# State-space layers beside mixture-of-experts matmuls: an out projection with standing weights, ten pair additions, and a new order of work on TensorE and ScalarE

## The edit

In every iteration the out projection is made in two pieces. `project` has the weights `wo` stationary and the gated output `yg` moving, which leaves the result with channels on the partitions; ScalarE copies it to SBUF (`place_delta`); `turn_back` adds it, transposed by products with the identity, to the residual's product. Before, each 128x128 block of `yg` was stationary and `wo` moved. `psW` has one use more for it in an iteration.

`PAIRED` grows from eight to ten steps: in those GpSimd adds two products, and TensorE has one sum of 512 columns in place of two.

The order changes. On TensorE `x0` of a group stands at step 14 two iterations ahead (`AHEAD` 2), where it stood at step 0 one iteration ahead; `x1`, `z0`, `z1`, `bcdt` and the transposes stand one or two steps sooner, `dt0` stays and `dt1` is one step later. Except in steps 7, 14 and 15 (`SUM_FIRST`) the sums come behind the experts' products, the pre-work and the skip product of their step; before, they came first, except in step 0. On ScalarE some pieces change their step, and the copy of the first half's sums comes ahead of softplus. The experts' tables are shifted by up to three steps.

```diff
 PRE = ("x0", "x1", "z0", "z1", "bcdt", "dt0", "dt1")
-PE_AT = {0: ["x0"], 1: ["x1"], 2: ["z0", "z1"], 5: ["bcdt"], 6: ["dt0", "dt1"], 8: ["out"], 13: ["transposes"]}
-ACT_AT = {1: ["params", "dtu1"], 2: ["turn0", "norm"], 3: ["sums1"], 5: ["x0"], 6: ["x1"], 7: ["z0", "z1"], 8: ["silu"], 10: ["turn1", "bcdt"], 11: ["dt0", "dt1"],
-          12: ["softplus", "sums0"], 13: ["centre"], 14: ["added"], 15: ["dtu0"]}
+AHEAD = {"x0": 2, "x1": 1, "z0": 1, "z1": 1, "bcdt": 1, "dt0": 1, "dt1": 1, "outT": -1, "out": -1, "T": 2}
+PE_AT = {0: ["x1"], 1: ["z0"], 2: ["z1"], 4: ["bcdt"], 6: ["dt0"], 7: ["dt1"], 8: ["outT"], 9: ["out"], 12: ["T"], 14: ["x0"]}
+SUM_FIRST = (7, 14, 15)
+ACT_AT = {1: ["params", "dtu1", "norm"], 2: ["turn0"], 4: ["sums1", "x0"], 5: ["x1"], 6: ["z0"], 7: ["z1", "silu"], 10: ["bcdt", "turn1"], 11: ["dt0"],
+          12: ["sums0", "dt1", "softplus"], 13: ["outT"], 14: ["added"], 15: ["centre", "dtu0"]}
 GIVEN = {4: 0, 9: 5, 13: 8}
 POOL_AT = {3: ["gate1"], 6: ["rstd"], 10: ["dt"], 11: ["dtu"], 12: ["gate0"]}
-G_AT = [-9, -8, -6, -5, -4, -3, -2, -1, 3]
-U_AT = [6, 8, 9, 11, 12, 14, 15, 19, 20]
-D_AT = [10, 10, 11, 13, 14, 18, 18, 21, 22]
-T_AT = 5
-PAIRED = [0, 1, 2, 5, 8, 13, 14, 15]
+G_AT = [-8, -7, -6, -5, -4, -3, -2, 0, 1]
+C_AT = [-3, -2, -1, 0, 1, 2, 3, 5, 6]
+U_AT = [5, 7, 9, 10, 12, 13, 15, 17, 19]
+V_AT = [7, 9, 10, 12, 13, 15, 17, 19, 21]
+D_AT = [9, 9, 10, 12, 13, 15, 17, 19, 21]
+T_AT = 4
+P_SUM = 11
+PAIRED = [0, 1, 2, 5, 7, 8, 9, 13, 14, 15]
 LNEXP = "natural_log_exp_and_others"
...
 
-    order = [("T", 0)] + [(what, 0) for k in sorted(PE_AT) for what in PE_AT[k] if what in PRE] + [("T", 1)]
+    order = [("T", 0)] + [(what, 0) for what in PRE] + [("T", 1), ("x0", 1)]
     for i in range(NIT):
         for k in sorted(PE_AT):
             for what in PE_AT[k]:
-                if what in PRE and i + 1 < NIT:
-                    order.append((what, i + 1))
-                if what == "out" and i > 0:
-                    order.append(("out", i - 1))
-                if what == "transposes" and i + 2 < NIT:
-                    order.append(("T", i + 2))
-    order.append(("out", NIT - 1))
+                t = i + AHEAD[what]
+                if 0 <= t < NIT:
+                    order.append((what, t))
+    order += [("outT", NIT - 1), ("out", NIT - 1)]
     return {use: n for n, use in enumerate(order)}
...
                             spread(a, s, j, free)
-                        if k == 11 and i + 2 < NIT:
+                        if k == 10 and i + 2 < NIT:
                             weights(i + 2)
...
 
-                def out_projection(t):
+                def project(t):
                     pe.wait_ge(ygated, NH * (t + 1))
+                    pe.wait_ge(wfree, W["outT", t])
+                    for c in range(NH):
+                        ins = pe.matmul(psW[:, :], lhsT=wo[:, layer(t) * NH + c, :], rhs=yg[t % 2][:, c, :], start=(c == 0), stop=(c == NH - 1))
+                    ins.then_inc(wready, 1)
+
+                def turn_back(t):
                     pe.wait_ge(wfree, W["out", t])
                     pe.matmul(psW[:, :], lhsT=ident[:, :], rhs=flat(group(t)), start=True, stop=False)
                     for q in range(G):
-                        for c in range(NH):
-                            ins = pe.matmul(psW[:, q * T:(q + 1) * T], lhsT=yg[t % 2][:, c, q * T:(q + 1) * T], rhs=wo[:, layer(t) * NH + c, :], start=False, stop=(q == G - 1 and c == NH - 1))
+                        ins = pe.matmul(psW[:, q * T:(q + 1) * T], lhsT=yg[t % 2][:, 0, q * T:(q + 1) * T], rhs=ident[:, :], start=False, stop=(q == G - 1))
                     ins.then_inc(wready, 1)
...
 
+                def work(i, k):
+                    for what in PE_AT.get(k, ()):
+                        t = i + AHEAD[what]
+                        if not 0 <= t < NIT:
+                            continue
+                        if what in PRE:
+                            pre(t, what)
+                        if what == "outT":
+                            project(t)
+                        if what == "out":
+                            turn_back(t)
+                        if what == "T":
+                            transposes(t)
+
                 transposes(0)
-                for k in sorted(PE_AT):
-                    for what in PE_AT[k]:
-                        if what in PRE:
-                            pre(0, what)
+                for what in PRE:
+                    pre(0, what)
                 transposes(1)
+                pre(1, "x0")
                 for i in range(NIT):
                     for k in range(NSTEP):
-                        if k == NK:
-                            skip(i, 1)
-                        if k > 0:
+                        if k in SUM_FIRST:
                             sum_states(i, k)
...
                             gate(n)
-                        for what in PE_AT.get(k, ()):
-                            if what in PRE and i + 1 < NIT:
-                                pre(i + 1, what)
-                            if what == "out" and i > 0:
-                                out_projection(i - 1)
-                            if what == "transposes" and i + 2 < NIT:
-                                transposes(i + 2)
-                        if k == 0:
-                            skip(i, 0)
+                        work(i, k)
+                        if k % NK == 0:
+                            skip(i, k // NK)
+                        if k not in SUM_FIRST:
                             sum_states(i, k)
-                out_projection(NIT - 1)
+                project(NIT - 1)
+                turn_back(NIT - 1)
 
...
 
+                def place_delta(t):
+                    act.wait_ge(wready, W["outT", t] + 1)
+                    act.activation(yg[t % 2][:, 0, :], psW[:, :], ACT.Copy).then_inc(wfree, 1)
+
                 def added(t):
...
                 centre(0)
-                for k in sorted(ACT_AT):
-                    for what in ACT_AT[k]:
-                        pre(0, what)
+                for what in ("params", "norm", "x0", "x1", "z0", "z1", "silu", "bcdt", "dt0", "dt1", "softplus"):
+                    pre(0, what)
                 centre(1)
                 place_dtu(0, 0)
                 for i in range(NIT):
                     for k in range(NSTEP):
                         if k > 0 and assisted(i, k - 1):
                             move_given(i, k - 1)
-                        for n in stream([a + 5 for a in G_AT], i, k):
+                        for n in stream(C_AT, i, k):
                             place_gate(n)
                         if k == T_AT + 5 and i >= FIRST - 1 and (i - FIRST + 1) % NF == 0 and (i - FIRST + 1) // NF < NDF:
                             place_x((i - FIRST + 1) // NF)
-                        if k == 12 and i > FIRST and (i - FIRST) % NF == 0:
+                        if k == P_SUM and i > FIRST and (i - FIRST) % NF == 0:
                             place_sum((i - FIRST) // NF - 1)
                         for what in ACT_AT.get(k, ()):
                             if i + 1 < NIT:
                                 pre(i + 1, what)
                             if what == "centre" and i + 2 < NIT:
                                 centre(i + 2)
+                            if what == "outT" and i > 0:
+                                place_delta(i - 1)
                             if what == "added" and i > 0:
...
                 copy_sums(NIT - 1, 1)
+                place_delta(NIT - 1)
                 added(NIT - 1)
...
                         scan_step(i, k)
-                        for n in stream([a + 2 for a in U_AT], i, k):
+                        for n in stream(V_AT, i, k):
                             act_product(n)
```

## What the kernel has to compute

```python
# state-space layer, for each of 4 layers; D_INNER 256, 16 states
xs, z = split(layer_norm(x) @ Wi.T)
u = silu(causal_conv4(xs) + cb)
dt, Bc, Cc = split(u @ Wx.T)
dt = softplus(dt @ Wdt.T + bdt)
def step(h, inp):                       # scan over the 128 tokens
    h = exp(dt_t * A) * h + dt_t * B_t * u_t
    y = sum over states (h * C_t)
y = (ys + u * Dp) * silu(z)
x = y @ Wo.T + x                        # the out projection
# experts, dense: every expert sees every token
g = h @ Wg[e]; up = h @ Wu[e]
expert_outs = (silu(g) * up) @ Wd[e]    # weighed by gating_probs, and a shared expert
# routed layer: top 2 of 8 experts, capacity 1024, gelu
```

## The kernel as it stood

| what | value |
|---|---|
| median of 3 runs | 2886.13 us (2884.73 to 2886.28) |
| the profiled execution's own time | 2885.38 us |
| its span in the profile | 2883.6 us |
| TensorE matmul busy | 2454.6 us (85%) |
| VectorE busy | 2060.6 us (71%) |
| GpSimd busy | 2007.4 us (70%) |
| ScalarE busy | 1547.3 us (54%) |
| DVE scan of one step, x512 | 2285 ns |
| DVE input term of one step, x395 | 1223 ns |
| GpSimd weighing of one step | 2356 to 2359 ns |
| GpSimd pair addition, x136 | 1266 ns |

### Its profile

One profiled execution on the slowest core, in us unless ns is written; L12 is line 12 of the kernel. 1 busy time (PEld: TensorE's weight loads), 2 busy tenths in 40 slices (PEclk: granted clock), 3 DMA queues, 4 the chain that ended last, 5 costly groups with the idle time before them and its releaser, 6 DMA issues. The chain is left out here.

```text
span 2883.6 us, 23236 instructions
## 1 busy us (share of the span) xinstructions
PE 2454.6 (85%) x6258; PEld 1087.5 (38%) x6258; DVE 2060.6 (71%) x2022; ACT 1547.3 (54%) x2398; POOL 2007.4 (70%) x1234
## 2 busy tenths in 40 slices
PE   5488898998998888888888888988888699999586
PEld 3133333433333333333333333333333244444364
DVE  4389999999999887777777787787778633333221
ACT  2367767767766655565556565555665233232132
POOL 3389999999997877777777777777777622222176
PEclk9799998998899989999999999999999799999798
DMA  7345645644646666555555655666555330000154
GB/s 207 142 144 188 231 158 170 226 165 139 203 157 220 213 210 217 181 187 186 185 198 200 202 176 206 206 213 209 187 185 176 130 104 15 31 15 9 38 113 72
DMA packets 217995, 462.39 MB, mean 160 GB/s; under 512 B 29644, under 2 KB 111506, under 8 KB 217746
## 3 DMA queue, kind: packets, MB, share of 16 engines
q1 hardware_dynamic: 204178, 449.66, 46.9%
q0 software_dynamic: 11264, 7.98, 1.8%
q10 hardware_dynamic: 2432, 3.38, 0.3%
HBM read 437.51 MB, written 23.99 MB: 160 GB/s over the span
## 5 line engine op out<-in xcount | busy, mean ns | idle before, releaser
L811 DVE TENSOR_TENSOR_SCAN hh<-dA,psdB 128x1024 f32<-128x1024 f32 x512 | 1168.0, 2285 | 79.8 <-ACT dA L717 19.9
L886 POOL TENSOR_TENSOR gg<-hh,Clo 128x1024 f32<-128x1024 f32 x408 | 960.5, 2356 | 373.3 <-DVE hh L811 368.1
L554 PE MATMUL psY<-gg,ident 128*128 128x512 f32 x1776 | 922.7, 648 | 82.3 <-POOL gg L890 43.7
L717 ACT ACTIVATE dA<-dt,Acur 128x508 f32<-128x508 f32 x1024 | 668.1, 708 | 21.3 <-DVE hh L811 20.4
L800 DVE TENSOR_TENSOR psdB<-psT,Blo 128x1024 f32<-128x1024 f32 x395 | 483.2, 1223 | 112.5 <-ACT psT L692 99.5
L554 PEld LDWEIGHTS psY<-gg,ident 128*128 128x128 f32 x1776 | 341.0, 202 | 581.7 <-issue 381.2
L1276 DVE TENSOR_TENSOR ac<-sg,d_bank 128x512 f32<-128x512 f32 x144 | 99.1, 688 | 242.9 <-PE d_bank L1126 189.9
L730 ACT ACTIVATE late<-psdB 128x512 f32<-128x512 f32 x144 | 86.0, 597 | 312.2 <-PE psdB L580 312.2
L535 PE MATMUL psW<-xnT,wcur 128*128 128x512 f32 x512 | 234.7, 600 | 20.6 <-DMA diag<-diags_l 18.8
L886 POOL TENSOR_TENSOR gg<-hh,late 128x1024 f32<-128x1024 f32 x104 | 243.7, 2359 | 12.1 <-PE psY L554 8.4
L1175 ACT ACTIVATE sg<-d_bank 128x512 f32<-128x512 f32 x144 | 86.0, 597 | 261.0 <-PE d_bank L1122 255.0
(11 more groups left out here) (168 smaller groups left out, 2953.1 us busy)
## 6 DMA issues: line engine op xcount, KB each, us to landing
Blo<-rows SPq DMA_DIRECT2D x280, 512.0 KB, 5.3
Clo<-rows SPq DMA_DIRECT2D x280, 512.0 KB, 4.8
late<-rows SPq DMA_DIRECT2D x104, 512.0 KB, 6.4
wcur<-taps_l SPq DMA_DIRECT2D x32, 512.0 KB
disp<-fw SPq DMA_DIRECT2D x16, 528.0 KB, 8.1
dx<-disp SPq DMA_DIRECT2D x16, 528.0 KB
fw<-in_Wg SPq DMA_DIRECT2D x32, 256.0 KB, 5.0
fw<-in_Wu SPq DMA_DIRECT2D x32, 256.0 KB, 4.6
```

Source lines behind the costliest of these rows:

```text
L554: ins = pe.matmul(psY[:, :], lhsT=ident[:, :], rhs=gg[k % NGB][:, j, :], start=False, stop=(k % NK == NK - 1 and j == last - 1))
L717: ins = act.activation(dA[k % NDA][:, j, :, 1:T], dt[i % 2][:, c, :, 1:T], ACT.Exp, scale=Acur[i % 2][:, s:s + 1])
L811: dve.tensor_tensor_scan(out=hh[k % NHB][:, :, :].rearrange("p c t -> p (c t)"), data0=dA[k % NDA][:, :, :, :].rearrange("p c q t -> p (c ...
L886: ins = pool.tensor_tensor(gg[k % NGB][:, :, :], hh[k % NHB][:, :, :], tile(Clo, Chi, slot(i, s)), ALU.mult)
```

## Expected

The prediction took the order of TensorE's work to bound the second half: -2.2 + 0.8 - 4.5 = -5.9 us for 17 iterations, -100 us, of which two thirds, -65 us, gave 2821 us; predicted 2820 us, range 2765 to 2892.

## Timing with the edit

New time over old: 0.9645, so faster.

The kernel takes 2784.93 us as the median of 4 runs (2781.01 to 2785.85), against 2886.2 us for the kernel before: 101 us less, a ratio of 0.9645 with a 95% interval of 0.9629 to 0.9662. The profiled execution spans 2779.3 us, 104 us less than before.

A forecast was written before the change was run, and what follows sets the result against it.

The forecast's parts named there:

- TensorE sets the pace beside the experts, and the first half hardly moves: About 920 to 2220 us: TensorE busiest at 87%, some 10 us idle per iteration; first half bound by VectorE and GpSimd (95%).
- Only two thirds of the sum would come, as the engines wait on each other: Whole kernel: of -100 us two thirds was taken, -65 us, with VectorE's share rising to 85%.
- The sum without the discount: Second half: -2.2 + 0.8 - 4.5 = -5.9 us for 17 iterations, -100 us if all is on the path.
- Two more pair additions save 2.2 us an iteration: Second half: four sum instructions of 0.55 us leave TensorE, -2.2 us; GpSimd pays 2 x 1.27 us from idle time.
- The projection costs 0.8 us more: Second half, TensorE: 16 instructions of 0.15 us become four of 0.51 us and eight short ones, +0.8 us an iteration.
- The new order takes 4.5 us of waits out of an iteration: Second half, TensorE: about 2 us from the skip product's wait and about 2.5 from the step products' waits.
- The skip product's 3.3 us wait: Middle of an iteration: of 3.2 us, about 2 go, as ScalarE's copy precedes softplus and the projection stands ahead.
- The step products' waits: Second half: of 3.6 us waiting for ScalarE, about 2.5 go, with a step between them and dense work before the sums.
- The way in which it might have ended slower: Projection stalls TensorE at the single PSUM bank, ScalarE's copies come later: +1 us each in 32 iterations, 2918 us; slower: 0.15.

## Review

### Why the prediction was right, and where its terms were not

The main cause of the 101 us is the order of work on TensorE, and in it the move of the state sums, and of the second channel half's skip product, behind the work that is ready. Each sum waits for a product that GpSimd has to finish. With the experts' products and the pre-work put in front of the sum in their step, TensorE does work that is ready while GpSimd finishes. That move alone took the kernel before from 2886 to 2808.5 us, 77 us; with the sums alone put in front again in the changed kernel, in every step but the first of each channel half, it took 134 us more (2785 to 2919 us). In the first of the two runs the skip product moved as well, and its wait was the largest that went (46.3 us of 78 in fourteen iterations), so the share of the sums in the 77 us isn't known. The shifted tables brought nothing beyond it that could be seen: the full new order, with the old projection and eight pairs, took 2810.8 us. But they aren't idle: with them the waits are longer and the clock is higher (0.96 against 0.92), and both end at the same length, 1037.7 and 1037.8 us for fourteen iterations. And they need the sums behind: with the sums in front the changed kernel was 64 us slower than the kernel before with the same ten pairs (2854.9 us). The new projection then took off 12 us and the two pair additions 14 us.

The forecast was 65 us less (2820 us), and it was 101 us less, inside the stated range. Point by point:

- *TensorE sets the pace beside the experts, and the first half hardly moves.* Right. The iterations of the second half went from 78.6 to 71.4 us, those of the first from 55.8 to 55.6 us, where VectorE and GpSimd are busy for 94% and 93% of the time.
- *Only two thirds of the sum would come, as the engines wait on each other.* This didn't hold for the whole, and it isn't one factor for all. With ten pairs in the kernel before, TensorE's busy time fell by 28.86 us in fourteen iterations, and they got shorter by 28.8 us: all of it was on the path. In the new order the same two pairs took 23.06 us off TensorE's busy time and 14.9 us off the stretch, which is two thirds.
- *The sum without the discount, 5.9 us in each of 17 iterations or 100 us.* That it stands beside the 101 us measured is luck. An iteration got 7.2 us shorter, not 5.9. Only the iterations 15 to 29 got that much shorter (the first of them 6.3 us); what follows them took 722.4 us before and 720.9 us after. And the changed kernel started iteration 15 later, at 985.85 us against 981.54 us.
- *Two more pair additions save 2.2 us an iteration.* In the old order 2.1 us (30 us in all). In the new order 1.1 us (72.5 to 71.4 us), as TensorE then waits more for the added pairs, 33.5 against 23.8 us in fourteen iterations.
- *The projection costs 0.8 us more.* Its instructions do cost more: the four long ones 27.4 / 14 = 1.96 us, the eight short ones (14.8 + 6.7) / 14 = 1.5 us, together 3.5 us, against 2.4 us for the sixteen of before. Yet the kernel gets 12 us faster by it, since two other waits of TensorE got shorter by 1.6 us an iteration. Its price was read from its own rows alone; the order that it makes wasn't in them.
- *The new order takes 4.5 us of waits out of an iteration.* By itself it made an iteration 4.5 us shorter (1100.20 to 1037.70 us for fourteen), but this is luck too: waits gave 1.4 us of it and faster instructions 3.0 us. In the changed kernel as a whole the waits fell by 2.4 us. The skip product's 3.3 us wait went altogether. It did so in the kernel before with the sums and the skip product put behind as well, where ScalarE still does softplus ahead of its copy: the work put in front of the skip product is enough. The step products' waits fell by 1.0 us (48.2 to 33.7 us in fourteen iterations) and not by 2.5: the second one's went, while the first one's grew from 2.1 to 2.4 us. And the second z product waits 32.7 / 14 = 2.3 us where it waited 0.9.
- *Missing: the clock.* TensorE's instructions themselves got faster. With the new order alone the same 2197 instructions took 918.90 instead of 961.15 us, 3.0 us an iteration, at a granted clock of 0.96 instead of 0.92. That this is worth time of its own was shown by adding work: zero products put into the waits for ScalarE made the kernel before 30 us faster (2855.6 us) at a clock of 0.96. The Trainium skill, "TensorE: Matmul & The Clock Gate", section "What's actually happening", says that the slow level is the default and that activity releases it. The traces agree as far as they go: two products of 512 columns took 1.91 us behind waits and 1.02 us away from them, and with the added products in the waits the granted clock rose from 0.92 to 0.96.

The way in which it might have ended slower, a stall of the projection at the one shared PSUM bank, is there but small: the projection waits 5.5 us for ScalarE in fourteen iterations.

How the 7.2 us of an iteration split between waits and clock can't be stated as two independent shares. With the sums and the skip product put behind in the kernel before, an iteration lost 4.5 us, three quarters of it waits (46 of 62 us in fourteen iterations), at a granted clock of 0.92 in both; with the new order alone it lost as much, two thirds of it by faster instructions (42 of 62 us). A step taken off one can appear in the other. What stays open is how much of the 77 us is the skip product's, why the projection in two pieces shortens the waits for GpSimd and for `xd`, and which of the shifted pieces keeps the clock up.

### What to carry to other kernels

In an engine that works in program order, put the instruction that waits for another engine's newest result last in its step, and what is ready ahead of it; here that move, of the state sums and one skip product, was worth 77 us of 2886. Where TensorE sets the pace, look at the durations behind its waits as well as at the waits: a product that takes twice its usual time shows what the wait costs on top. And before discounting a sum for engines that wait on each other, test whether work taken off the busiest engine shows in full: two pair additions more did in the old order (28.8 of 28.9 us), and in the new order by two thirds (14.9 of 23.1 us).

### What the runs showed of the hardware

In one iteration of the kernel before, waits of 2.05 and 1.35 us with two instructions between them were followed by four instructions of 512 columns at half speed (3.48 us, 1.88 us elsewhere). Two at full speed came next (1.02 us), then a wait of 3.21 us, and behind it instructions at half speed again (2.08 us for two). Filling the first two waits of every iteration of the second half with products whose weights were all zero raised the granted clock of the stretch from 0.92 to 0.96 and made a kernel with more work faster by 30 us, so products that add nothing but zeros keep the clock up too. The slower level did not follow every wait. After the change a wait of 2.50 us for GpSimd had products at full speed behind it:

```profile
1472.81 1.12 PE L556 MATMUL psY<-gg,ident 128*128 128x512 f32 x2 [2.50 <-POOL gg L910]
1473.77 1.02 PE L587 MATMUL psdB<-h_res,fw 128*128 128x512 f32 x2
1474.63 3.60 PE L537 MATMUL psW<-xnT,wcur 128*128 128x512 f32 x8
```

In one iteration of the kernel with the added products even a wait of 3.69 us did, while in others 3.21 us were followed by products at half speed:

```profile
1332.57 1.13 PE L548 MATMUL psY<-u,diag 128*128 128x512 f32 x2 [3.69 <-ACT yg L706]
1333.53 1.02 PE L555 MATMUL psY<-gg,ident 128*128 128x512 f32 x2
```

So the length of the last wait alone does not tell which clock the products behind it get.
